# Own-feature products of the second graph layer made behind the first, and row degrees counted by TensorE

## The edit

For groups 0 to 5, the transposes, logits, softmax and own-feature products of layer two are made at the end of layer one's group (`turned_features`, `next_features`); VectorE weights and sums them over the experts, ScalarE's queue stores the sums to HBM (`accd`), and layer two loads them back (`acc_in`) and adds its means' products onto them. Group 6 is done inside layer two, behind its first pass. The own-feature weights of layer two get a buffer of their own (`gwf`). In layer one VectorE's counting (`count`) is gone: TensorE multiplies each 128x448 piece of A by a 128x128 block of ones, 49 matmuls for each pass.

```diff
+        gwf = sb("gwf", [P, 2, 2, EXPERTS * D], f16)
...
+        ones16 = sb("ones16", [P, P], f16)
...
+        wts2 = sb("wts2", [P, NT, EXPERTS], f32)
...
+        acc_in = addr[:, 0:TG * D].bitcast(f32).rearrange("p (j d) -> p j d", j=TG)
...
+        accd = dram("accd", [NP, D], f32)
...
-                        ge(sp, a_counted, along(lambda g_: PASSES[kind, g_, b][4][u], g, lo), nop=True)
...
+                def sums_in(g, lo):
+
+
+                    for k in range(ACCS):
+                        sp.wait_ge(f_st[k], 16 * stores_of(k) * (TG if lo == TG - 1 else TG - 1))
+                    for j in range(TG):
+                        ge(sp, acc_done, NT + g * TG - TG + j + 1, nop=True)
+                        sp.dma_start(acc_in[:, j, :], rows(accd)[:, g * TG + j, :]).then_inc(acc_ld[j], 16)
+
...
+                    if l == 1 and first:
+                        sp.wait_ge(landed, TURNS + 1)
+                    if l == 1:
+                        sums_in(g, lo)
                     tiles_of_a(g, lo, 1)
...
+                def feature_stores(g):
+                    for j in range(TG):
+                        act.wait_ge(feat_done, g * TG + j + 1)
+                        act.dma_start(rows(accd)[:, g * TG + j, :], acc[:, j % ACCS, :]).then_inc(f_st[j % ACCS], 16)
...
+                def feature_sums(g):
+
+
+                    for j in range(TG):
+                        dve.wait_ge(f1_done, g * TG + j + 1)
+                        if j >= ACCS:
+                            dve.wait_ge(f_st[j % ACCS], g * (16 * stores_of(j % ACCS)) + 16)
+                        weighted(j, None).then_inc(feat_done, 1)
+                    dve.wait_ge(feat_done, g * TG + TG)
+
+                def weighted(s, onto):
+
+
+                    for e in range(EXPERTS):
+                        of_e = ps_out[s % 2][:, e * D:(e + 1) * D]
+                        so_far = onto if e == 0 else acc[:, s % ACCS, :]
+                        if so_far is None:
+                            ins = nc.vector.tensor_scalar(acc[:, s % ACCS, :], of_e, wts[:, s, 0:1], None, ALU.mult)
+                        else:
+                            ins = nc.vector.scalar_tensor_tensor(acc[:, s % ACCS, :], of_e, wts[:, s, e:e + 1], so_far,
+                                                                 ALU.mult, ALU.add)
+                        if e < EXPERTS - 1:
+                            link(ins)
+                    return ins
...
-                    def count(b):
-
-                        cols = slice(b * HR, (b + 1) * HR)
-                        for half in range(2):
-                            ge(dve, early_st[half], 16 * early_before((lo, b)))
-                        ge(dve, agg_lo, 4 * G + 2 * b)
-                        if b == 0:
-                            ge(dve, inv_st, 16 * g)
-                        for u in range(TG):
-                            dve.wait_ge(a_in[u], along(lambda g_: 16 * PASSES[l, g_, b][3][u] + 16, g, lo))
-                            of_u = inv[:, cols] if u == 0 else mean[:, u % 2, :]
-                            nc.vector.reduce_sum(of_u, a_ring[:, u, :, :].rearrange("p c r -> p r c"), AX).then_inc(a_counted, 1)
-                            dve.wait_ge(a_counted, TG * (2 * g + b) + u + 1)
-                            if u > 0:
-                                add = nc.vector.tensor_tensor(inv[:, cols], inv[:, cols], of_u, ALU.add)
-                                if u < TG - 1:
-                                    link(add)
-                        add.then_inc(cnt_ready, 1)
...
+                                weighted(s, None).then_inc(acc_done, 1)
+                            else:
+                                if lo == 0 and s < ACCS:
+                                    dve.wait_ge(f_st[s], 16 * TG * stores_of(s))
+                                dve.wait_ge(acc_ld[s], LD0[s] + 16 * (g + 1))
...
+                    if l == 0 and lo < TG - 1:
+                        dve.wait_ge(acc_done, g * TG + TG)
+                        softmax(2 * g + 1, 1)
+                        link(nc.vector.tensor_copy(wts2[:, bass.ds(g * TG, TG), :], wts[:]))
+                        feature_sums(g)
...
+                        if l == 0:
+                            for cc in range(TG):
+                                last = nc.tensor.matmul(ps_cnt[b][:, 0:HR], ones16[:], a_ring[:, u, cc, :],
+                                                        start=(u == 0 and cc == 0), stop=(u == TG - 1 and cc == TG - 1))
+                            if u == TG - 1:
+                                last.then_inc(cnt_done, 1)
...
-                    if l == 0:
-                        pe.wait_ge(cnt_ready, 2 * g + b + 1)
-                        nc.tensor.matmul(ps_cnt[b][:, 0:HR], ones_f[:], inv[:, b * HR:(b + 1) * HR],
-                                         start=True, stop=True).then_inc(cnt_done, 1)
...
+                def next_features(g, unit):
+
+
+                    for j in range(TG):
+                        if j >= 2:
+                            pe.wait_ge(feat_done, g * TG + j - 1)
+                        if j == 1:
+                            pe.wait_ge(lg_read, unit + 1)
+                        products(j, [zT[:, j, :, kc, :] for kc in range(2)], gwf, True, True).then_inc(f1_done, 1)
...
+                        if l == 1:
+                            ge(pe, acc_done, G * TG + before(j, 2))
+                            if lo == 0 and j < 2:
+                                pe.wait_ge(feat_done, NT - j)
...
                     aggregate(g, lo, 0, logits)
+                    if l == 1 and lo == 0:
+                        next_features(TG - 1, 2 * TG - 1)
                     if lo == 0:
-                        pe.wait_ge(gw_lo, 4 * (l + 1))
+                        pe.wait_ge(gw_lo, 6 + 2 * l)
                     experts(range(3))
                     early_sums(lo, 0)
                     aggregate(g, lo, 1)
                     experts(range(3, TG))
                     early_sums(lo, 1)
+                    if l == 0 and lo < TG - 1:
+                        turned_features(zs2, g * TG, 2 * g + 1, 1, lambda js: pe.wait_ge(lo2_done, g * TG + TG))()
+                        next_features(g, 2 * g + 1)
 
                 alike(pe, l, layer)
```

More of the change, by code:

```diff
@@ L48, in known, with stores_of @@
     return sum(EARLY[s]) if b < HALVES[s] else 0
+def stores_of(k):
+    return (TG - 1 - k) // ACCS + 1
 def early_before(at):
@@ L87, in passes @@
     order += [(1, g, b, range(known(g, b), TG)) for g in range(TG) for b in range(2)]
-    table, n, last, loads, counted = {}, 0, [0] * TG, [0] * TG, [0] * TG
+    table, n, last, loads = {}, 0, [0] * TG, [0] * TG
     for l, g, b, us in order:
-        table[l, g, b] = (us, n, list(last), list(loads), list(counted))
+        table[l, g, b] = (us, n, list(last), list(loads))
         for u in us:
-            if l == 0:
-                counted[u] = TG * (2 * g + b) + u + 1
             n += 1
@@ L212, in build @@
         gw_raw = [c(4 * EXPERTS * D)]
+        gwf_raw = c(2 * EXPERTS * D)
         z1_words = zs1[:].rearrange("p t s d -> p (t s d)").bitcast(f32)
@@ L217, in build @@
         x1 = c(TG * D).rearrange("p (j d) -> p j d", j=TG)
-        gw_raw.append(z1_words[:, c.at:c.at + 4 * EXPERTS * D])
+        gw_raw.append(z1_words[:, c.at:c.at + 2 * EXPERTS * D])
         xn2 = c(TG * D).rearrange("p (j d) -> p j d", j=TG)
@@ L288, in build @@
         agg_hi, agg_lo = sem("agg_hi"), sem("agg_lo")
-        a_counted, cnt_ready, cnt_done = sem("a_counted"), sem("cnt_ready"), sem("cnt_done")
+        cnt_done = sem("cnt_done")
         early_evac, early_st, early_ld = sem("early_evac"), sems("early_st", 2), sems("early_ld", 2)
@@ L293, in build @@
         w_done, acc_done = sem("w_done"), sem("acc_done")
+        f1_done, feat_done = sem("f1_done"), sem("feat_done")
+        f_st = sems("f_st", ACCS)
+        acc_ld = x_ld
+        LD0 = [16 * TG * (3 if j < len(PIECES) else 1) for j in range(TG)]
         hi2_done, lo2_done = sem("hi2_done"), sem("lo2_done")
@@ L368, in _ @@
             sp.dma_start(gw_raw[0], gw[0]).then_inc(gw_in, 16)
+            sp.dma_start(gwf_raw, gw[1][:, 2 * EXPERTS * D:4 * EXPERTS * D]).then_inc(gw_in, 16)
             def loads(g):
@@ L416, in _ @@
                 sp.wait_ge(xp_st[i], 16 * TG)
-            sp.wait_ge(gw_lo, 4)
+            sp.wait_ge(gw_lo, 6)
             sp.wait_ge(bound_ready, 1)
@@ L663, in _, with split_gw @@
             nc.scalar.copy(m_sb.rearrange("p c e -> p (c e)"), ps_kv[1][:, 0:512]).then_inc(gm_copied, 1)
[L665 to L670, removed]
+            def split_gw(into, raw, n):
+                for kc in range(n):
+                    nc.scalar.activation(into[:, 0, kc, :], raw[:, kc * EXPERTS * D:(kc + 1) * EXPERTS * D], ACT.Copy,
                                          scale=WS).then_inc(gw_hi, 1)
-            split_gw(0)
+            act.wait_ge(gw_eye, 1)
+            split_gw(gws, gw_raw[0], 4)
```

(144 more changed lines are left out.)

17 lines of the change are left out of this document (6 added, 11 removed).

## The computation

```python
row, col = (edge_index[0], edge_index[1])
z = x
for l in range(L):
    logits = z @ envW[l] + envb[l]
    weights = jax.nn.softmax(logits / TAU, axis=-1)
    agg = _scatter_mean(z[col], row, N)        # sums over neighbours / max(degree, 1)
    combined = jnp.concatenate([agg, z], axis=-1)
    outputs = jnp.einsum('nd,kdo->nko', combined, W[l]) + z[:, None, :]
    z = jnp.einsum('nk,nko->no', weights, outputs)
    z = jax.nn.relu(z)
```

## The kernel as it stood

| what | time |
|---|---|
| median of three executions | 3493.76 us (3492.69 to 3494.14) |
| the profiled execution, and its span | 3490.26 us, 3488.3 us |
| TensorE busy / weight loads / VectorE / ScalarE / GpSimd | 2217.2 / 1210.2 / 1936.2 / 342.6 / 1672.7 us |
| GpSimd's scatters: share of the chain that ended last | 44% |
| 1300 to 1500 us: TensorE, VectorE, GpSimd busy of 200 us | 94.22, 91.55, 151.34 us, clock 0.73 |
| 2300 to 2500 us: the same | 170.18, 57.85, 151.03 us, clock 0.93 |
| 2700 to 2900 us: the same | 193.65, 92.42, 0 us, clock 0.98 |
| VectorE's counts of A in layer one, 98 of 128x448 from 128x3136 | 462.5 + 77.3 us, 5506 and 5520 ns each |
| TensorE's idle time ahead of the last six passes of layer one (each ended by a load of A) | 35.33, 46.22, 23.59, 14.18, 11.77, 36.00 us |
| layer two: transposes of groups 1 to 6 start at | 2796.21, 2870.09, 2945.29, 3009.84, 3074.55, 3131.36 us |

### Its profile

One profiled execution on the slowest core, in us unless ns is written; L12 is line 12 of the kernel. 1 busy time (PEld: TensorE's weight loads), 2 busy tenths in 40 slices (PEclk: granted clock), 3 DMA queues, 4 the chain that ended last, 5 costly groups with the idle time before them and its releaser, 6 DMA issues.

```text
span 3488.3 us, 32970 instructions
## 1 busy us (share of the span) xinstructions
PE 2217.2 (64%) x11465; PEld 1210.2 (35%) x11465; DVE 1936.2 (56%) x2655; ACT 342.6 (10%) x610; POOL 1672.7 (48%) x1718
## 2 busy tenths in 40 slices
PE   0011103888668775254585749589866999989288
PEld 0011102445534332122243324244433444444266
DVE  7988896555467756243260633416146355563765
ACT  0000001444000000000000000000000111110032
POOL 0000005777777777777777777777771000000253
PEclk9995555999889888577788979899987999999589
DMA  9920002111552210203133332324414334332121
GB/s 403 426 96 0 0 0 79 43 45 42 178 163 66 65 53 12 65 0 93 39 111 104 80 99 69 116 68 135 121 47 130 124 110 122 93 101 82 35 64 50
DMA packets 300856, 325.21 MB, mean 93 GB/s; under 512 B 63073, under 2 KB 286561, under 8 KB 293826
## 3 DMA queue, kind: packets, MB, share of 16 engines
q1 hardware_dynamic: 234452, 228.39, 21.0%
q10 hardware_dynamic: 11102, 84.93, 5.8%
q0 software_dynamic: 55184, 10.35, 2.0%
HBM read 209.22 MB, written 114.31 MB: 93 GB/s over the span
## 4 chain that ended last, share of the span: by engine, by line
POOL 45%; PE 20%; DVE 17%; issue 16%; DMA 2%; ACT 0%; POOLq 0%; DVEq 0%; SPq 0%; ACTq 0%
POOL A L510 44%; PE ps L1447 8%; PE ps L1380 6%; DVE arena L831 6%; DVE arena L833 5%; PE ps L1520 2%; PE ps L1280 2%; PE ps L1509 2%; DVE mean L1060 1%; DMA arena<-in_dst 1%; PE ps L1488 1%; DMA A<-cnt,addr 0%; DVE acc L1114 0%; PE ps L1416 0%; DVE arena L847 0%
## 5 line engine op out<-in xcount | busy, mean ns | idle before, releaser
L510 POOL DMA_INDIRECT A<-cnt,addr x1612 | 1569.0, 973 | 1053.6 <-DVE cnt L909 537.6
L1380 PE MATMUL ps<-arena,zs 128*128 128x448 f16 x2744 | 548.2, 364 | 389.9 <-DMA arena<-A 389.8
L1380 PEld LDWEIGHTS ps<-arena,zs 128*128 128x128 f16 x2744 | 274.0, 100 | 659.0 <-issue 310.7
L1060 DVE TENSOR_REDUCE mean<-arena 128x448 f32<-128x3136 f16 x84 | 462.5, 5506 | 2.9
L1280 PE MATMUL ps<-ident,arena 128*128 128x128 f32 x256 | 58.0, 420 | 441.3 <-DVEq L873 364.8
L1403 PE MATMUL ps<-arena 128*128 128x448 f16 x1680 | 318.9, 353 | 0.0
L528 POOL IOTA arena<- 128x49 f32 x1 | 0.2, 182 | 592.9 <-PE ps L1447 592.9
L1447 PE MATMUL ps<-gws,zT 128*128 128x512 f16 x1176 | 284.0, 398 | 0.0
L1060 DVE TENSOR_REDUCE inv<-arena 128x448 f32<-128x3136 f16 x14 | 77.3, 5520 | 366.6 <-DMA arena<-A 366.3
L1447 PE MATMUL ps<-gws,aggT 128*128 128x512 f16 x1176 | 265.3, 379 | 0.7 <-DVE aggT L1095 0.6
L1035 DVE SCALAR_TENSOR_TENSOR lg<-ps,envb_sb 128x28 f32<-128x28 f32 x14 | 2.6, 186 | 436.3 <-PE ps L1425 435.1
(11 more groups left out here) (234 smaller groups left out, 2160.5 us busy)
## 6 DMA issues: line engine op xcount, KB each, us to landing
arena<-A SPq DMA_DIRECT2D x196, 784.0 KB, 5.3
A<-zs ACTq DMA_DIRECT2D x49, 1568.0 KB, 32.8
A<-cnt,addr POOLq DMA_INDIRECT x1612, 2.1
arena<-in_x SPq DMA_DIRECT2D x49, 128.0 KB, 2.3
xTd<-arena SPq DMA_DIRECT2D x49, 128.0 KB, 1.7
zs<-xpd SPq DMA_DIRECT2D x49, 128.0 KB, 4.1
xn2d<-zs SPq DMA_DIRECT2D x49, 128.0 KB, 1.7
out<-zs SPq DMA_DIRECT2D x49, 128.0 KB, 1.8
```

The costliest lines, as they stand in the source:

```text
L510: nc.gpsimd.indirect_dma_start(A, bass.IndirectOffsetOnAxis(ap=addr[:, at:at + 1], axis=0), cnt16[:, at:at + 1], None).then_inc(arrived, 16)
L1060: nc.vector.reduce_sum(of_u, a_ring[:, u, :, :].rearrange("p c r -> p r c"), AX).then_inc(a_counted, 1)
L1380: last = nc.tensor.matmul(ps_agg[b][half][:, 0:HR], zs[:, ct, part_, half * P:(half + 1) * P], a_ring[:, u, cc, :], start=(ct == us[0] * T ...
```

## On the chip

The kernel now needs 1.3% less time.

| | time |
|---|---|
| before, median of four executions | 3493.27 us (3492.69 to 3494.14) |
| after, median of four executions | 3445.72 us (3441.36 to 3451.40) |
| ratio after to before | 0.9865, 95% interval 0.9848 to 0.9882 |
| profiled executions, spans | 3488.3 us before, 3444.0 us after |
| TensorE busy, before and after | 2217.2 and 2332.4 us |

What follows compares the result with a forecast made beforehand. GpSimd's scatters were taken to pace layer one, TensorE to bound layer two, VectorE its short groups after the change. Saving 71 us in layer two, less 6 in layer one and about 8 for clock, gave 57: 3437 us, range 3415 to 3465.

Steps and rivals of the forecast that it cites:

- Layer one absorbs what is added: Layer one: TensorE's waits hold about 22 us of features and 2 x 9.3 us of counting per group.
- the group-5 features: End of layer one: they may push pass (6, 0) back some 20 us, absorbed by 36 us ahead of the last pass.
- The last pass was to cost 6 us more: Layer one, behind the last scatter: plus 9.3 us of counting, minus a 3.01 us wait, about +6 us.
- Each group loses 22 us of work and keeps part of it as waits for VectorE: Layer two: about 22 us leave each of groups 1 to 6, not all gained; 71 us saved over all groups.
- TensorE's clock behind the new gaps: TensorE runs slower behind its new gaps, costing about 8 us.
- group 0: 3 us of loss allowed: Layer two, group 0: 3 us lost, as it still makes group 6's features.
- VectorE becomes the bound of the short groups: Layer two, short groups: VectorE becomes the bound; it closes group 1 9 us behind TensorE's next start.
- The strongest way to the other side: 41 us added per group outgrow layer one's waits: last pass 60 us late, layer two only 40 us shorter, 3520 us.

## Review

### Why the prediction was right, and which of its terms were mis-sized

**The main cause.** The own-feature products of six groups left layer two, where TensorE was busy 98 of 100 us (2800 to 2900 us), for layer one, where it waited for the scatters. Layer two went from 507.5 to 460.7 us, and layer one's end stayed at 2713 us. With this part of the change alone the kernel took 3450.4 us; with the products put back into layer two, and the rest left, 3480.3 us; with the counting alone 3492.6 us, as before (3493.0).

**Layer one absorbs what is added: held.** The prediction let the group-5 features push pass (6, 0), the first half of group 6, back by 20 us and the 36 us wait ahead of the last pass swallow it. The pass came 16.4 us later and the wait shrank to 28.25 us. The last pass was to cost 6 us more (9.3 of counting less the wait of 3.0) and cost 3.5; the sum had left out that the old f32 matmul of the counts (1.84 us) goes too. None of this showed in the profiled run, as GpSimd's last scatter was issued 4 us earlier in it (2622.99 for 2626.96 us) and the pass began 3.6 us earlier. The prediction had no such term: here it was lucky by some 4 us.

**Each group loses 22 us of work and keeps part of it as waits for VectorE: held in kind, too large in size.** Forecast and measured savings, in us, a group counted from TensorE's last product of one group to that of the next:

| group | 0 | 1 | 2 | 3 | 4 | 5 | 6 | sum |
|---|---|---|---|---|---|---|---|---|
| forecast | -3 | 15 | 15 | 12 | 12 | 9 | 11 | 71 |
| measured | -9.3 | 9.8 | 13.7 | 8.3 | 7.5 | 6.6 | 10.3 | 46.9 |

The forecast took 8 us off its sum for TensorE's clock behind the new gaps, which leaves 63, so it gave layer two 16 us too much. Some 6 of these lie in group 0 and some 10 in groups 1 to 6. Of the 57 us forecast for the kernel 47.6 came, and not fewer, as the 6 us allowed for layer one did not show.

**One mis-sized term is that clock: 8 us allowed, 15 net in groups 1 to 6.** The changed kernel by stretches of 2 us behind a wait of 4.20 us and one of 9.15 us (columns: the stretch, TensorE's busy us and matmuls, and further on its granted clock as a share of full speed, ahead of the DMA columns):

```profile
2825.60:2827.60 2.00, 1.98 (x5) 0.74 (x6) 0.05 (x1) 0.00 (x0) 0.00 (x0) 0.50 0.59 159
2827.60:2829.60 2.00, 2.00 (x6) 0.76 (x5) 0.00 (x0) 0.00 (x0) 0.00 (x0) 0.50 1.02 349
2829.60:2831.60 2.00, 2.00 (x7) 0.71 (x5) 0.52 (x2) 0.00 (x0) 0.00 (x0) 0.56 1.09 379
2831.60:2833.60 2.00, 2.00 (x11) 0.88 (x9) 1.80 (x4) 0.00 (x0) 0.00 (x0) 1.00 1.01 351
...
3007.00:3009.00 2.00, 1.91 (x5) 0.74 (x6) 0.12 (x2) 0.00 (x0) 0.00 (x0) 0.50 0.74 188
3009.00:3011.00 2.00, 2.00 (x6) 0.69 (x5) 0.00 (x0) 0.00 (x0) 0.00 (x0) 0.50 0.70 219
3011.00:3013.00 2.00, 2.00 (x8) 0.80 (x7) 0.47 (x1) 0.00 (x0) 0.00 (x0) 0.68 1.09 379
3013.00:3015.00 2.00, 2.00 (x11) 0.88 (x9) 1.76 (x5) 0.00 (x0) 0.00 (x0) 1.00 0.50 173
```

Behind either wait TensorE starts at 0.50, its level of 1.2 GHz, and issues 5 or 6 matmuls in 2 us; some 6 us on it is at 1.00, 2.4 GHz, with 11. The Trainium skill says the same of the two levels (TensorE: Matmul & The Clock Gate, Part 1): the clock passes a gate that is either at half or at full rate. The trace agrees, with 0.50 and 1.00 in the rows above and values between them only where a stretch holds the change.

The means' products of groups 1 to 6 are busy for 133.5 us, added up from the timeline. At full clock they would be busy for 111: 42 tiles at 2.59 us from start to start, and 0.16 us at the end of each of 14 rows. The 22 us between are about 2 us behind each of eleven waits; behind the twelfth, of 2.65 us, nothing is lost. The kernel before had slow products in these groups too, in the products of A behind its transposes (12.18 us for 56 in group 2, 10.77 in group 1), 7.5 us in all, and these went with the transposes. That leaves 15 us.

The waits had no such miss, but only in sum. The forecast kept 58 us of the 132 us of work as waits (six times 22, less the 74 saved in groups 1 to 6). The changed kernel waits 75.8 us for VectorE in groups 1 to 6, and 17.6 us of waits that the kernel before had around its transposes and logits went, which the forecast had not counted: 58.2 us net, right by two misses that cancel. By these figures 132 - 58 - 15 = 59 us are saved, for 56 measured. That the clock explains the miss in groups 1 to 6 is argued from these sums; no run kept the waits and raised the clock.

**The other is group 0: 3 us of loss allowed, 9.3 measured.** It makes group 6's features as before but no longer between the means, so TensorE waits 0.60 and 2.34 us for the feature sums and 3.98 us for the second evacuation, and its 18.2 us of means took 21.95.

**VectorE becomes the bound of the short groups: held, with TensorE still on the path.** The prediction saw its end of a group 9 us behind TensorE's next start, and in groups 3 to 6 TensorE now waits 9 to 14 us for it. With 6.6 us more of VectorE's work at each end the kernel took 3489.6 us, 43.9 more than without: nearly all of it showed.

**Not in the prediction:** the stage behind layer two takes 2.7 us longer. One of these goes to VectorE's end of the last group, which now trails TensorE by more (GpSimd waits 13.52 us for 12.50 up to the mask of the last column). Where the other 1.7 us come from is open.

**The strongest way to the other side did not come:** it had the last pass 60 us late. With the products moved and VectorE's reductions left where they were, 22.26 us of waiting remained ahead of it.

### What to carry to other kernels

Work that can be done early belongs in a stage that waits for something else, and it pays by what bounds the stage it leaves: the moved products alone took 42.6 us off the kernel. Work taken off an engine that bounds nothing pays nothing: the counting alone freed VectorE of 592 us of busy time and left the kernel's time as it was. Price the gain by the bound that comes next, not by the work that goes: six groups gave up 132 us of work and became 56 us shorter, since the second engine's evacuation and its end of a group had run under cover of that work. And count a new gap of 4 us or more ahead of TensorE twice, once for its length and once for the half clock behind it, less the gaps of the old kernel that go.

### What the runs showed of the hardware

- Behind a wait of 4.20 us TensorE's granted clock stood at 0.50. Behind waits of 3.83 and 3.98 us (2918.86 and 2793.19 us) it was 0.80 and 0.66 over the first 2 us and 0.50 over the next. The products behind any of them cost about 2 us more. Behind a wait of 2.65 us (3163.12 us, last row of means) the rows show 1.00 throughout.
- 49 counting matmuls of 128x448 cost 9.3 us a pass on TensorE at full clock (7 in 1.33 us from start to start), where VectorE took 7 x 5.5 = 38.5 us for the same sums; being four times cheaper bought nothing, as neither bounded layer one.
- GpSimd's scatters ran within half a percent of the same pace with VectorE nearly idle as with it busy: 151.11 us busy of 200 with VectorE at 27.25 us (changed kernel, 1300 to 1500 us), 151.34 with it at 91.55 us (kernel before), 151.03 with it at 113.72 us (the feature products alone). From about 543 us on the last of them came 2076 to 2085 us later in all six traces.
